# A fused attention and expert layer on one core: the last step's down projections by halves, and group 2's closing work at other places

**Profiler page.** The page is one execution under the profiler, slowest core; times in us unless marked ns, Lnnn a source line. Parts: engine busy times, 40 slices in busy tenths (PEclk is TensorE's granted clock), DMA queues, the critical chain, the costliest instruction groups (busy, mean ns, idle before and its releaser), DMA issues.

```text
span 323.5 us, 6341 instructions
## 1 busy us (share of the span) xinstructions
PE 300.2 (93%) x2232; PEld 238.5 (74%) x2248; DVE 228.9 (71%) x534; ACT 146.9 (45%) x297; POOL 166.9 (52%) x250
## 2 busy tenths in 40 slices
PE   7989899989989999999989999999999999999970
PEld 3867556666766676677778888989889888877760
DVE  3567865878796878759666486684966849657685
ACT  3633365545636456558433434535326353261410
POOL 4960165854536355474362573726646274586714
PEclk9999999999999999999999999999999999999995
DMA  6766685040313120000514050140502206042111
GB/s 185 232 203 214 195 328 167 3 136 28 105 23 98 42 63 5 2 5 5 195 43 155 2 176 22 46 151 2 197 2 98 98 5 196 0 132 99 34 32 32
DMA packets 27540, 30.38 MB, mean 94 GB/s; under 512 B 3026, under 2 KB 18998, under 8 KB 27510
## 3 DMA queue, kind: packets, MB, share of 16 engines
q1 hardware_dynamic: 27012, 29.75, 28.5%
q10 hardware_dynamic: 498, 0.23, 0.3%
HBM read 22.27 MB, written 7.50 MB: 92 GB/s over the span
## 4 chain that ended last, share of the span: by engine, by line
PE 65%; DVE 12%; issue 8%; SPq 5%; POOL 5%; ACT 2%; DMA 1%; POOLq 0%; DVEq 0%; ACTq 0%
PE banks L1335 20%; PE banks L1382 12%; PE banks L1265 7%; PE banks L1292 4%; PE banks L1263 4%; POOL silu_w L621 4%; PE banks L1274 3%; DVE m_neg L866 3%; PE banks L1278 2%; PE banks L1318 2%; PE banks L1296 2%; PE banks L1368 1%; PE banks L1324 1%; DVE hid_w L1062 1%; PE banks L1236 1%
## 5 line engine op out<-in xcount | busy, mean ns | idle before, releaser
L1335 PE MATMUL banks<-f_hi,up_gate 128*128 128x512 f32 x256 | 97.4, 418 | 2.0 <-DVE hid_w L1062 1.1
L866 DVE TENSOR_REDUCE m_neg<-banks 128x2 f32<-128x512 f32 (+1 forms) x96 | 64.5, 687 | 25.6 <-PE banks L1265 24.7
L621 POOL TENSOR_TENSOR silu_w<-silu,wb_sb 128x512 f32<-128x512 f32 x48 | 62.4, 1315 | 20.7 <-ACT silu L775 15.7
L680 ACT ACTIVATE probs<-banks 128x1024 f32<-128x1024 f32 x64 | 48.4, 808 | 34.1 <-PE banks L1274 34.1
L775 ACT ACTIVATE silu<-banks,gate_b 128x512 f32<-128x512 f32 x64 | 43.5, 684 | 44.5 <-PE banks L1335 32.2
L1062 DVE SCALAR_TENSOR_TENSOR hid_w<-banks,b_cols,silu_w 128x512 f32<-128x512 f32 x48 | 35.8, 747 | 36.7 <-POOL silu_w L621 34.6
L1335 PEld LDWEIGHTS banks<-f_hi,up_gate 128*128 128x128 f32 x256 | 48.3, 189 | 13.2 <-DVE hid_w L1062 3.9
L1382 PEld LDWEIGHTS banks<-down_w,hid_w 128*128 128x128 f32 x384 | 50.1, 191 | 3.9
L1382 PE MATMUL banks<-down_w,hid_w 128*128 128x128 f32 x384 | 50.5, 275 | 0.0
L1335 PE MATMUL banks<-f_lo,up_gate 128*128 128x512 f32 x128 | 50.1, 392 | 0.0
L550 POOL TENSOR_TENSOR step<-step 1x1 f32<-1x1 f32 x64 | 11.7, 183 | 67.6 <-ACT probs L680 67.6
(11 more groups left out here) (177 smaller groups left out, 477.6 us busy)
## 6 DMA issues: line engine op xcount, KB each, us to landing
wb_sb<-w_rows SPq DMA_DIRECT2D x48, 256.0 KB, 4.4
q_st<-qk_rows SPq DMA_DIRECT2D x8, 384.0 KB
k_st<-qk_rows SPq DMA_DIRECT2D x32, 96.0 KB
x_sb<-in_L_attn_x_dram SPq DMA_DIRECT2D x4, 256.0 KB, 4.1
qk_rows<-qk_parts SPq DMA_DIRECT2D x2, 512.0 KB, 3.1
qk_rows<-qk_parts SPq DMA_DIRECT2D x1, 1024.0 KB, 4.5
qk_rows<-xb_sb SPq DMA_DIRECT2D x1, 1024.0 KB, 4.8
qk_rows<-x SPq DMA_DIRECT2D x1, 1024.0 KB, 5.2
```

Source lines behind the costliest of these rows:

```text
L621: pool.tensor_tensor(silu_w[e % 2][:], silu[e % 2][:], wb_sb[s % 2][:, e, :], ALU.mult).then_inc(silu_w_done, 1)
L680: act.activation(probs[r][:, lo:lo + w], bank, ACT.Exp).then_inc(exp_done, 1)
L866: dve.tensor_reduce(dst, max_bank[k % 2].rearrange("p (h k) -> p h k", h=heads), AX.X, ALU.max, negate=True).then_inc(max_done, 1)
L1335: last = pe.matmul(bank, w, f[s % NF][:], start=(k == 0), stop=(k == 2))
```

**Old kernel.**

| what | value |
|---|---|
| median of 3 runs | 325.22 us (325.21 to 327.62) |
| the profiled execution | 325.52 us, span in the trace 323.5 us |
| TensorE, matmuls busy | 300.2 us (93% of the span) |
| VectorE busy | 228.9 us (71%) |
| GpSimd busy | 166.9 us (52%) |
| ScalarE busy | 146.9 us (45%) |
| `hid_w` on VectorE, line 1062 | 747 ns each |
| `silu_w` on GpSimd, line 621 | 1315 ns each |
| the last step's units 0 to 7 on VectorE | 296.28 to 312.70 us |
| behind the last unit, to the last `xb_sb` | 312.70 to 321.33 us |

**Task.**

```python
x = L0_attn_x                                        # (8, 256, 128): 2048 tokens
x = _layernorm(x + attention(x))                     # 16 heads, causal, position slopes
xf = x
for j in range(2):                                   # two rounds of the same experts
    gate = xf @ router_W[j] + router_b[j]
    weights = softmax over the top 2 of 6 experts
    h = xf @ exp_Wup + exp_bup                       # 6 experts
    h = silu(h @ exp_Wg + exp_bg) * h
    combined = weighted sum of (h @ exp_Wdown + exp_bdown)
    s = the same for 2 shared experts, summed
    y = xf + combined + s
    xf = y * rsqrt(mean(y * y) + 1e-6) * norm_w[j]
return _layernorm(x + xf)
```

**Modification.** In the last step, GpSimd takes the root of group 1's variance behind expert 1 in place of expert 0, and the root of group 2's mean of squares behind expert 3 in place of expert 2. ScalarE takes group 2's squares behind unit 3 in place of unit 2. VectorE takes group 2's residual (`end_residual`) and the first statistics (`end_stats`, new as a function) behind unit 5, the rest of the moments behind unit 6, and the last scaling (`end_norm`, called by `end`) behind the first two operations of each half of group 3. TensorE leaves out the down projection of expert 5 within unit 7, and runs expert 5 and the two shared experts for tiles 0 and 1, then for tiles 2 and 3.

```diff
--- before.py
+++ after.py
@@ -619,9 +619,9 @@
 
                         wait_from_1(pool, hid_done, N * s + unit_of(s, e) - 1)
                     pool.tensor_tensor(silu_w[e % 2][:], silu[e % 2][:], wb_sb[s % 2][:, e, :], ALU.mult).then_inc(silu_w_done, 1)
-                    if e == 0 and s > 1 and steps[s - 2][1] == C - 1:
+                    if e == (1 if is_last(s) else 0) and s > 1 and steps[s - 2][1] == C - 1:
                         rstd_end(steps[s - 2][0])
-                    if e == 2 and s:
+                    if e == (3 if is_last(s) else 2) and s:
                         rms(s - 1)
                     if e == E - 1 and is_last(s):
                         rstd_end(NG - 2)
@@ -793,7 +793,7 @@
                         high_part(s + 2)
                     if s == 0 and u == 1:
                         router_tanh(1)
-                    if u == (2 if s + 1 == len(steps) else 3) and s:
+                    if u == 3 and s:
                         mean_square(s - 1)
                     if u == 4 and s + 1 < len(steps):
                         weights_t(s + 1)
@@ -1093,12 +1093,14 @@
                     last = dve.scalar_tensor_tensor(out=x_end[q][:, t, :], in0=y_end[q][:, t, :], scalar=rms_inv[:, t:t + 1], in1=x1[:, g * GT + t, :], op0=ALU.mult, op1=ALU.add)
                 last.then_inc(xend_done, 1)
 
-            def end_moments(g, q):
+            def end_stats(g, q):
                 wait_from_1(dve, xend_done, g + 1)
                 for t in range(GT):
                     last = dve.bn_stats(stats2[:, t, :], x_end[q][:, t, :])
                 last.then_inc(bn2_done, 1)
                 dve.wait_ge(cast_done, 2)
+
+            def end_moments(g, q):
                 wait_from_1(dve, bn2_done, g + 1)
                 for t in range(GT):
                     last = dve.bn_aggr(mv2[:, t, :], stats2[:, t, :])
@@ -1128,6 +1130,7 @@
                     if u == 6:
                         end_residual(s, g, q)
                     if u == 7:
+                        end_stats(g, q)
                         end_moments(g, q)
 
             def end(s):
@@ -1149,9 +1152,11 @@
                         route(s + 2, steps[s + 2][1], (0,) if u == 4 else (1, 2))
                     if s + 1 == len(steps):
 
-                        behind(s - 1, {1: 2, 2: 3, 3: 6, 4: 7}.get(u, 0))
+                        behind(s - 1, {1: 2, 2: 3, 5: 6}.get(u, 0))
+                        if u == 5:
+                            end_stats(NG - 2, (s - 1) % 2)
                         if u == 6:
-                            end(s - 1)
+                            end_moments(NG - 2, (s - 1) % 2)
                     elif s:
                         behind(s - 1, u)
                     if u == 2 and s > 1:
@@ -1164,6 +1169,7 @@
                 dve.tensor_tensor(y_sum[q][:, tiles, :], half_bank[half].rearrange("p (t d) -> p t d", t=GT)[:, tiles, :], y_out[g][:, tiles, :], ALU.add).then_inc(half_sum, 1)
                 dve.wait_ge(half_sum, half + 1)
                 dve.tensor_tensor(y_end[q][:, tiles, :], y_sum[q][:, tiles, :], norm_all[:, C - 1, :].rearrange("p (o d) -> p o d", o=1).broadcast_to((P, TB, D)), ALU.mult).then_inc(half_scaled, 1)
+            end(len(steps) - 2)
             for half, tiles in enumerate(halves):
                 dve.wait_ge(half_scaled, half + 1)
                 dve.wait_ge(half_rms, half + 1)
@@ -1527,7 +1533,7 @@
 
                             wait_from_1(pe, ysum_done, s)
                             down(s, q, w_t[q], down_b_parts[:], True, False, range(TB, GT))
-                        for e in {3: (0,), 4: (1,), 5: (2, 3), 6: (4,), 7: (5,)}[u]:
+                        for e in {3: (0,), 4: (1,), 5: (2, 3), 6: (4,), 7: ()}[u]:
                             down_expert(s, e)
                     elif u == 3:
                         pe.wait_ge(hsum_done, s + 1)
@@ -1542,11 +1548,14 @@
                         if s + 2 < len(steps):
                             gates(s + 2)
             end_step = len(steps) - 1
-            wait_from_1(pe, hid_done, N * end_step + E + 1)
-            down(end_step, 1, hid_s[0], down_w[:, E, :], False, False)
-            wait_from_1(pe, hid_done, N * end_step + E + 2)
             for half in range(2):
-                down(end_step, 1, hid_s[1], down_w[:, E, :], False, True, range(TB * half, TB * half + TB)).then_inc(half_down, 1)
+                tiles = range(TB * half, TB * half + TB)
+                wait_from_1(pe, hid_done, N * end_step + E)
+                down(end_step, 1, hid_w[(E - 1) % NHID], down_w[:, E - 1, :], False, False, tiles)
+                wait_from_1(pe, hid_done, N * end_step + E + 1)
+                down(end_step, 1, hid_s[0], down_w[:, E, :], False, False, tiles)
+                wait_from_1(pe, hid_done, N * end_step + E + 2)
+                down(end_step, 1, hid_s[1], down_w[:, E, :], False, True, tiles).then_inc(half_down, 1)
 
 
 _INS = ['L0_attn_x', 'L0_attn_Wq', 'L0_attn_bq', 'L0_attn_Wk', 'L0_attn_Wv', 'L0_attn_Wo', 'L0_attn_bo',
```

**Forecast.** The prediction took TensorE as nearly full in the last step, stopped by late VectorE units or a silu. The last up product starts about 2.4 us earlier, the tail gives some back, about 2.3 us go: 322.9 us, range 321.5 to 324.3.

**Effect.** Faster: a run takes 1.0% less time than it did.

| what | before | after |
|---|---|---|
| median of 6 runs | 325.71 us (325.11 to 327.62) | 322.77 us (322.21 to 323.22) |
| ratio of the times | | 0.9897 (0.9865 to 0.993) |
| the profiled execution, its span | 325.52 us, 323.5 us | 322.36 us, 320.6 us |
| TensorE matmuls, VectorE busy | 300.2, 228.9 us | 300.1, 228.0 us |
| GpSimd, ScalarE busy | 166.9, 146.9 us | 167.4, 147.0 us |

A forecast was written before the change was run, and what follows sets the result against it.

The forecast's parts named there:

- within 1%: Outcome class for the whole kernel's time against the kernel before: within 1% of it, given a chance of 0.79.
- The mechanism: Last step: closing work of groups 1 and 2 stands ahead of units in the queues; TensorE waits 2.5 and 0.6 us.
- The 0.68 us for the scaling: Tail, VectorE: group 2's last scaling, moved from between units 6 and 7, runs before the first half's residual, taking 0.68 us.
- The feared case: Last step and tail: GpSimd's multiplies double VectorE's scaling and residual, units 6 and 7 no earlier, some 1.2 us added: 326.4 us.

**Why the prediction was right.**

The prediction was 322.9 us, with 321.5 to 324.3 us as its range and "within 1%" as the likeliest case; 322.77 us was measured, ratio 0.9897 (0.9865 to 0.993), so the move lies at the 1% line and the interval crosses it. That the two times lie 0.13 us apart is partly luck. The prediction took 2.3 us off 325.22 us, the median of the first three executions of the kernel before; all six give 325.71 us, and by the medians 2.94 us went. In the traces 2.63 us of that lie in the last step and its tail, and 0.34 us ahead of anything that the change moved.

The mechanism was right. The main cause of the gain is that three closing operations no longer stand ahead of ready work at the front of two in-order queues: the root of group 1's variance and that of group 2's mean of squares on GpSimd, and the squares on ScalarE. These three moves alone, on the kernel before, gave a ratio of 0.9919 (0.9904 to 0.9934), and in the trace 2.37 of the 2.63 us by which the last step and its tail became shorter. The whole change with these three undone stood at a ratio of 0.9954 (0.9939 to 0.9969), and 1.57 of the 2.63 us were lost.

- *TensorE's waits of 2.5 us for VectorE's products and 0.6 us for a silu go, but for 0.4 us; the last up product starts about 2.4 us earlier.* Right: 0.4 us were left, and the product started at 307.94 in place of 310.83 us, 2.89 us earlier, of which 0.34 us lie ahead of the last step: 2.55 us.
- *The waits come from the squares, the roots, and the four residual operations of 2.51 us ahead of unit 4.* Right for the squares and the roots; for the residual operations only as long as GpSimd and ScalarE are late. One of TensorE's waits before, 0.98 us for unit 5, comes from those operations and the moments behind them, and it goes by either cure. With the three moves on GpSimd and ScalarE undone and the rest of the change kept, unit 5 came ahead of the residual operations, and the waits for VectorE were 1.6 us in place of 2.5. With VectorE's moves undone and the others kept, the operations took 3.12 us ahead of unit 4 again, and still TensorE's wait for VectorE's expert products stayed at 0.4 us and the tail's first residual came 0.31 us earlier than with the whole change, at a ratio of 0.9912 (0.9897 to 0.9927). There units 4 and 5 have just enough room: TensorE has the down projections of experts 2 to 4 to do before it needs both, unit 5 ended at 308.32 us, and the last up product, which waits for it, started at 308.37 us. So VectorE's moves add nothing to the other three. VectorE's moves alone were not run; together with the halves, and with GpSimd and ScalarE late, they bring 1.06 us in the trace, of which the halves alone have 0.55.
- *The first half's projections end near 310.8 us, the second half's near 312.4 us.* Right within 0.4 us: the sums on VectorE that wait for them started at 310.73 and 312.07 us.
- *The tail gives back the second half's add and scale and group 2's scaling; the first half's residual starts near 314.1 in place of 316.44 us.* The place was right, and the time nearly: 313.47 us, which is 2.63 us earlier without the 0.34 us ahead of the last step, where 2.34 were forecast. The 0.68 us for the scaling were too much. With the scaling back between units 6 and 7, along with the rest of VectorE's order, the time from the second half's sum to this residual was 1.03 us in place of 1.40: the scaling holds the residual up by 0.37 us. The rest of it falls in time in which VectorE would have had to wait for the first half's root, which GpSimd ended at 312.99 us.
- *The feared case, that GpSimd's multiplies double VectorE's operations and units 6 and 7 come no earlier.* The doubling happens, but with GpSimd and ScalarE early TensorE does not wait for it. In the change the scaling (`y_end`, 128x512) took 1.10 us beside GpSimd in place of 0.68 us, while the residual operations took 1.13 us behind unit 5, where GpSimd is idle. With them back ahead of unit 4 they took 3.12 us beside GpSimd. With the change units 6 and 7 came at 307.43 and 309.18 us, in place of 310.69 and 311.95 us.

The halves of the down projections, one of the change's largest edits, bring 0.55 us alone (ratio 0.9983, 0.9973 to 0.9993) and 0.07 us in the trace on top of the rest: the first half is ready earlier, but VectorE's queue puts the second half's add and scale and group 2's scaling ahead of the first half's residual.

How the three moves share the gain is only partly settled. With group 1's root alone put back, the trace loses 0.61 us, against 1.57 us with all three, so the squares and group 2's root are worth 0.96 us together by difference; the measured ratio, 0.9947 (0.9928 to 0.9966), would allow a larger share of the first, and the other two were not undone one by one.

**What to carry to other kernels.**

In an in-order queue, look at what stands behind a waiting instruction, and ask whether its input was ready: a root of 1.38 us that waited 2.88 us at the front of GpSimd, an engine that is busy half the time, squares that waited 4.33 us at the front of ScalarE, and a second root behind them delayed a TensorE whose matmuls filled 92% of the stretch. Follow such a delay through every queue before mending it, since a later engine's long operations (here 2.51 us on VectorE) can hold the chain up and yet have slack as soon as the first delay is gone. Making one part ready earlier is worth little if the engine that uses it has to work through the later part first: here the halves brought 0.07 us on top of the other moves.

**What the runs showed of the hardware.**

VectorE's residual operations on 128x128 elements, whose tensors all lie in SBUF, took 0.34 us at their fastest and up to 1.38 us beside GpSimd's multiply of 1.29 us, 1.04 us more; `hid_w`, which reads one tensor from PSUM and one from SBUF, kept its 0.74 to 0.75 us beside the same multiplies. The Trainium skill, SBUF — State Buffer, section Who interferes with whom, has it so: an instruction of VectorE with two inputs in SBUF contends with a GpSimd instruction that reads SBUF, and one with at most one SBUF input, outside the two-port modes, does not. The traces agree with both. GpSimd paid too: its addition on 128x4 elements took 0.23 us in the step ahead of the last, and 0.56 us in the last step of the change while VectorE scaled 512 columns from one tensor in SBUF by another.
